# Dummy matmuls around the first two weight folds of an attention and feed-forward layer

**Profile.** How to read it: one execution, slowest core, us unless ns; L and a number is a source line. 1 busy time by engine, 2 the same in 40 slices (tenths; PEclk the granted TensorE clock), 3 DMA queues, 4 the chain that set the end, 5 groups by cost and what they waited for, 6 DMA issues and landing times.

```text
span 85.8 us, 1841 instructions; the slowest of 8 cores (84.7 to 85.8 us)
## 1 busy us (share of the span) xinstructions
PE 78.1 (91%) x632; PEld 71.3 (83%) x632; DVE 53.4 (62%) x190; ACT 44.5 (52%) x147; POOL 33.8 (39%) x70
## 2 busy tenths in 40 slices
PE   4999799999999999999999978999989999999900
PEld 4997799988978989799797845989959999999800
DVE  3445344664929679677696869645361798984450
ACT  4124344759497968869688697610111345631000
POOL 5004972163966390842407052002199970000220
PEclk9999999999999999999999999999999999999996
DMA  1979999998869131074322300700000000000011
GB/s 43 174 272 303 289 330 313 311 318 281 226 178 311 67 117 39 0 239 159 71 90 90 155 0 0 245 0 8 0 0 0 0 0 0 8 4 0 0 61 61
DMA packets 3755, 10.21 MB, mean 119 GB/s; under 512 B 417, under 2 KB 802, under 8 KB 3746
## 3 DMA queue, kind: packets, MB, share of 16 engines
q1 hardware_dynamic: 3744, 10.09, 38.6%
q10 hardware_dynamic: 2, 0.00, 0.0%
HBM read 9.83 MB, written 0.26 MB: 118 GB/s over the span
## 4 chain that ended last, share of the span: by engine, by line
PE 61%; ACT 11%; DVE 9%; DMA 8%; issue 4%; SPq 1%; POOL 1%; POOLq 1%
ACT prob L460 9%; DMA wa_raw<-wa_dram 8%; PE t_ps L298 5%; PE o_ps L313 4%; PE a_ps L262 4%; PE q_ps L248 4%; PE q_ps L247 4%; PE q_ps L246 4%; PE b_ps L323 3%; DVE prob L562 3%; PE s_ps L287 3%; PE s_ps L428 3%; PE t_ps L428 2%; PE s_ps L433 2%; PE t_ps L433 2%
## 5 line engine op out<-in xcount | busy, mean ns | idle before, releaser
L723 POOL TENSOR_SCALAR prob<-prob,rrow 128x128 f32<-128x128 f32 (+1 forms) x32 | 13.1, 425 | 20.7 <-DVE rrow L569 20.5
L460 ACT ACTIVATE prob<-prob,nmax 128x128 f32<-128x128 f32 (+1 forms) x32 | 14.2, 445 | 5.4 <-DVE nmax L562 5.4
L736 POOL TENSOR_TENSOR rstd<-vareps,mhalf 128x1 f32<-128x1 f32 x4 | 2.2, 550 | 20.6 <-DVE vareps L595 20.6
L562 DVE CUSTOM_DVE_ANT_0 prob<-s_ps,mask 128x128 f32<-128x128 f32 (+1 forms) x32 | 9.6, 354 | 0.2
L246 PE MATMUL q_ps<-xt_hi,a_hi 128*128 128x256 f32 x28 | 8.0, 287 | 0.0
L248 PE MATMUL q_ps<-xt_hi,a_lo 128*128 128x256 f32 x28 | 7.9, 282 | 0.0
L247 PE MATMUL q_ps<-xt_lo,a_hi 128*128 128x256 f32 x28 | 7.9, 282 | 0.0
L262 PE MATMUL a_ps<-wa_raw 128*128 128x64 f32 x56 | 7.1, 270 | 0.0
L298 PE MATMUL t_ps<-ident,prob 128*128 128x128 f32 x48 | 7.0, 282 | 0.0
L262 PEld LDWEIGHTS a_ps<-wa_raw 128*128 128x128 f32 x56 | 6.9, 192 | 0.1
L287 PE MATMUL s_ps<-kt,q 128*128 128x128 f32 x32 | 6.4, 281 | 0.1
(11 more groups left out here) (150 smaller groups left out, 238.9 us busy)
## 6 DMA issues: line engine op xcount, KB each, us to landing
wa_raw<-wa_dram SPq DMA_DIRECT2D x8, 448.0 KB, 7.0
ff_raw<-wff_dram SPq DMA_DIRECT2D x6, 512.0 KB, 4.5
wb_raw<-wb_dram SPq DMA_DIRECT2D x8, 320.0 KB, 4.0
xt<-xt_dram SPq DMA_DIRECT2D x1, 256.0 KB, 3.2
out_dram<-y SPq DMA_DIRECT2D x2, 128.0 KB, 1.9
wkvat<-wkva_dram SPq DMA_DIRECT2D x1, 128.0 KB, 2.5
line<-line_dram ACTq DMA_DIRECT2D x1, 0.8 KB
```

Source lines behind the costliest of these rows:

```text
L460: last = nc.scalar.activation(prob[:, i, h, cols], prob[:, i, h, cols], ACT.Exp, bias=nmax[:, i, h, t:t + 1], scale=-1.0, accum_out=rowsum ...
L562: last = nc.vector.tensor_tensor_reduce(out=prob[:, i, h, cols], in0=s_ps[h][:, cols], in1=mask[:, (1 - t) * P:2 * P], scale=-SCALE, scala ...
L723: last = nc.gpsimd.tensor_scalar(prob[:, i, h, cols], prob[:, i, h, cols], rrow[:, i, h, t:t + 1], 1.0, ALU.mult, ALU.mult)
```

**Old kernel.**

| what | us |
| --- | --- |
| median of 2 runs (87.49 to 87.65) | 87.57 |
| profiled execution, its own time | 87.55 |
| span of the slowest core in that execution (core 3) | 85.8 |
| spans of cores 0 to 7 | 85.7, 85.4, 85.6, 85.8, 85.5, 84.7, 85.0, 85.2 |
| PE busy in the span of core 3 | 78.1 (91%) |

**Reference program.**

```python
q = (x @ Wq.T)                        # 16 heads of 128 plain + 64 rotary
ckv = x @ Wkva.T                      # 64 compressed + 64 rotary key
kv = rms_norm(ckv[..., :64], w) @ Wkvb.T
q_pe, k_pe = rotary(q_pe), rotary(ckv[..., 64:])
scores = einsum('bhqd,bhkd->bhqk', q_full, k_full) * SCALE
attn = softmax(where(causal, scores, min))
x = layernorm(x + (attn @ v) @ Wo.T)
x = layernorm(x + (silu(x @ w_gate.T) * (x @ w_up.T)) @ w_down.T)
```

**Patch.** TensorE's program has nine dummies instead of five ahead of `fold_a(0)`, and five further ones between `fold_a(0)` and `fold_a(1)`. All of them write the bank `t_ps[0]`, as the five did. Nothing else differs.

```diff
             last.then_inc(ckv_done, 1)
+            keep_busy(9, t_ps[0])
+            fold_a(0)
             keep_busy(5, t_ps[0])
-            fold_a(0)
             fold_a(1)
             pe.wait_ge(c_ready, 1)
             pe.wait_ge(ident_ready, 1)
```

**Predicted.** The prediction took the load of the second block of weights on core 3 as the bound: second fold at about 9.3 instead of 9.14, work behind it 0.15 to 0.2 later, median up about 0.2 to 87.75 us, range 87.35 to 88.15.

**After the run.** Change in run time: +0.35%.

| | before | after |
| --- | --- | --- |
| median, us | 87.63 (42 runs) | 87.92 (43 runs) |
| ratio, 95% interval | | 1.0035 [1.0024, 1.0046] |
| profiled execution, its own time | 87.55 | 87.97 |
| spans of cores 0 to 7 | 85.7, 85.4, 85.6, 85.8, 85.5, 84.7, 85.0, 85.2 | 84.7, 85.7, 85.6, 85.9, 86.1, 86.2, 84.8, 85.6 |

The change costs 0.3 us. For these two kernels the ratios leave out the executions of 88.8 us or more, most of which, where their cores are on record, show one core with a lower mean granted clock: over all comparisons in this document 12 of 82 of the kernel before and none of 55 of the changed one, a difference that no trace here explains.

What follows compares the result with a forecast made beforehand.

Steps and rivals of the forecast that it cites:

- A hole hides some of the dummies: On core 3, TensorE idles 0.77 us before the second fold, awaiting weights; the nine added dummies fall there, not quite fitting.
- The size: On core 3 the second fold starts at about 9.3 instead of 9.14; the median rises by about 0.2, to 87.75 us.
- Core 5, which did not wait for the load, would lose 1 us and not matter: Core 5's second fold goes from 8.05 to about 9.1; its span, 1.1 us shorter than core 3's, does not set the time.
- slow side: A core that did not wait before could lose its full 1 us and become the slowest, at 88.1 us.
- Nothing to win in the clock: TensorE's granted clock is at its full 2.4 GHz in every slice but the last, so dummies gain nothing behind the folds.

**Why the prediction was right in size, and on what it was wrong.**

**The main cause.** The change costs 0.3 us (87.63 to 87.92, ratio 1.0035 [1.0024, 1.0046]) because TensorE now issues dummies past the moment at which its next real work could have begun, and TensorE works in program order. Before, one of two things set that moment. On six of eight cores the second fold waited for its load (0.21 to 0.91 us), and on five of them that set the first query. On the other three cores it was a chain of the other engines: from the compressed-key products through ScalarE, VectorE and GpSimd to `a_lo`, the low part of the first pair's weights, which the first query multiplies. Core 6 before, TensorE and GpSimd:
```profile
6.59 0.84 PE L253 MATMUL t_ps<-warm 128*128 128x256 f32 x5
7.67 0.71 POOL L751 TENSOR_TENSOR rms<-msq,mhalf 128x2 f32<-128x2 f32 x1 [5.48 <-DVE msq L624]
8.10 1.06 PE L262 MATMUL s_ps<-wa_raw 128*128 128x64 f32 x8
8.37 0.40 POOL L708 TENSOR_SCALAR a_hi<-wa_raw 128x256 fp32r<-128x256 f32 x1
8.86 0.73 POOL L711 TENSOR_TENSOR a_lo<-wa_raw,a_hi 128x256 fp32r<-128x256 f32 x1
9.73 0.36 PE L246 MATMUL q_ps<-xt_hi,a_hi 128*128 128x256 f32 x1 [0.33 <-POOL a_lo L711]
```
The first query comes 9.73 - 6.59 = 3.14 us behind the first dummy, and exactly as much on cores 1 and 5. With the change TensorE's own path is longer than either: in the profiled execution the second fold begins 2.63 to 2.74 us behind the first dummy, the first query 3.61 us behind it (3.61 to 3.82 over the cores), and no line shows a wait. In the two profiled executions the latest first query moved from 10.39 to 10.82 us, by 0.43, and the time from 87.55 to 87.97, by 0.42. A run with twice the dummies puts the price on a sum: 14 more dummies cost 1.65 us, 0.12 each, with the rest of the span unchanged at 75.2 to 75.4 us.

**A hole hides some of the dummies: right, but there are two holes.** With only the four extra ones ahead of the first fold the ratio was 1.0000 [0.9974, 1.0026], and seven of eight cores still waited 0.26 to 0.73 us for the load; with only the five between the folds it was 0.9988 [0.9956, 1.0019]. If every dummy cost its issue time these would have been 1.0055 and 1.007. The prediction knew only the wait for the load. The traces of both halves show the second hole: on the five cores in them whose lines show no wait for a load the first query came 3.14 to 3.30 us behind the first dummy, against 3.14 before the change and 3.61 with the whole of it. So either half alone fits, or nearly fits, into the wait for `a_lo`, and both together overrun it by 0.47 us. How much of this reaches the time depends on when the load lands. The whole change, repeated in a dozen runs on another chip, gave 1.0011 [0.9987, 1.0034]: the changed kernel took 87.92 us again, the kernel before 0.2 us more than in the first comparison. Later loads there would account for that, but no trace of the kernel before was taken on that chip, so it is not shown.

**The size: about right, partly by luck.** The prediction took core 3, with its first dummy at 6.50, and had the second fold at about 9.3, 0.15 to 0.2 late. The path from the first dummy to that fold is 2.63 us, not 2.8: the largest part of the difference is the first fold, taken as 0.95 from a fold that stood behind a wait, where one without a wait took 0.81. Starting at 6.50 the path ends at 9.13, which is just when the load had let the fold begin before (9.14): on those numbers the change would have cost nothing. The cost comes from what the prediction kept fixed, the moment at which the dummies begin. It ranged over the cores from 6.33 to 6.90 before and from 5.80 to 7.20 after, though nothing ahead of the dummies differs between the kernels. The kernel before could bear a late one. A core that began at 7.20 would have had its first query at about 7.20 + 3.14 = 10.34 us (an estimate from the 3.14 above), no later than the 10.39 that a load gave core 0. In the run with only the five dummies between the folds a core did begin even later, at 7.46, and its first query came 3.15 us behind. With the whole change the core that began at 7.20 had it at 10.82. The late cores, 3, 4 and 5 (7.00 to 7.20), are the three with the longest spans after the change, 85.9 to 86.2 us.

**Why these began late.** What comes ahead of the dummies, five earlier dummies and then the eight products for the compressed keys, took longer on them. Core 4 and core 0 after the change:
```profile
4.29 1.52 PE L253 MATMUL t_ps<-warm 128*128 128x256 f32 x5
5.61 1.83 PE L373 MATMUL t_ps<-wkvat,xt 128*128 128x128 f32 x8
```
```profile
4.26 0.89 PE L253 MATMUL t_ps<-warm 128*128 128x256 f32 x5
4.99 1.05 PE L373 MATMUL t_ps<-wkvat,xt 128*128 128x128 f32 x8
```
By operation, the weight loads of the eight products on core 4 and then on core 0 (duration in ns, least, median and most):
```profile
L373 PEld LDWEIGHTS t_ps<-wkvat,xt x8: 289/333/338, 5.5 to 6.9; 128*128 128x128 f32 x8
```
```profile
L373 PEld LDWEIGHTS t_ps<-wkvat,xt x8: 188/192/192, 4.9 to 5.7; 128*128 128x128 f32 x8
```
The same instruction takes 333 ns on one core and 192 on the other. 192 ns is what a weight load of the folds takes too, at the full clock. What it takes at the lower one shows a run in which the second load came late and the granted clock had fallen to 0.50:
```profile
L263 PEld LDWEIGHTS s_ps<-wa_raw x8: 286/333/333, 12.9 to 14.4; 128*128 128x128 f32 x8
```
That is again 333 ns. So core 4 was still at the lower clock through nearly the whole step, while core 0 was past it. The column of the granted clock reads 1.00 in both, so it does not show this first rise; only the durations do. The Trainium skill, on the page TensorE: Matmul & The Clock Gate, in the section What's actually happening, says that TensorE begins at the lower of its two clock levels and that the moment of the rise varies from run to run. The difference between these two cores, 333 and 192 ns in the same step of one execution, agrees with that.

**Core 5, which did not wait for the load, would lose 1 us and not matter: wrong in the 1 us, and in this execution wrong in the rest too.** Its second fold moved from 8.05 to 9.74 us, by 0.9 for the dummies and by 0.8 for a start that was later anyway. But its first query, which decides, had waited for `a_lo` before; it moved from 9.47 to 10.72, by 0.8 for the start and only 0.47 for the dummies. With the same start it would not have mattered, as forecast. With the later one it became the slowest core (84.7 to 86.2 us of span). Which core is slowest is not a property of the core but of an execution; the prediction read it off one. It had a loss of the full 1 us as its slow side, with 88.1 us; the slowest of the 43 runs after was 88.57.

**Nothing to win in the clock: right for the two profiled executions.** The prediction read the full clock off every slice of the page. For the first slices that reading was wrong: on core 3, where it was taken, the dummies' weight loads took 330 ns in the median up to 4.8 us and 189 ns from 6.5 us on, while the column read 1.00 throughout. Around the wait it holds: the granted clock reads 1.00 on every core up to 80 us in both kernels, and on core 3 before, the weight loads took 192 ns in the fold ahead of the wait and in the one behind it. But this does not show that dummies there never serve the clock. With no dummies around the folds one execution took 87.79 us, with the granted clock at 1.00 up to 80 us; four others took 88.95 to 90.48, each with at least one core whose mean granted clock was 0.956 to 0.980, and no trace shows where in them it fell. With no dummies and the second load put behind two others as well, TensorE stood idle for 2.5 to 4.0 us ahead of the second fold, the granted clock fell to about half on every core (0.50 to 0.56 over a stretch of 2 us), and on the slowest core the stretch from that fold to the end took 91.7 - 12.95 = 78.8 us, against 85.8 - 9.14 = 76.7 us on the slowest core before: about 2 us for the clock. In the kernel before, the waits for the loads are 0.91 us at most in the profiled execution. The same page of the Trainium skill, in the section Loop structure matters more than you think, has long waits for DMA between matmuls bring TensorE back to its lower clock; this run agrees, and the profiled execution of before, with its short wait, shows no fall. What the change is worth in an execution in which the load lands much later was not measured.

**What to carry to other kernels.**

Filler work in an in-order engine is free only until the last of the things that its next real work waits for is there. That can be a load, or another engine's result, here `a_lo`: look for the second hole as well, since it bounds both what the filler costs and what a saving could win. Take the length of the hole at its shortest, from the latest start of the filler and the earliest end of the wait, over all cores and more than one execution; the starts here ran from 5.80 to 7.20 us in one execution. If filler is there to hold the clock, size it against the longest idle stretch that a trace shows. In the traces here idle stretches of up to 0.9 us with the dummies, and of up to 1.7 us without them, left the clock alone, and those of 2.5 us and more did not.

**What was not expected of the hardware.**

The first rise of TensorE's clock came at different moments on the cores of one execution, and this made the same eight products take 1.83 us on one core and 1.05 on another while the granted clock read 1.00 on both. And the fall after a long idle stretch outlasted that stretch: behind 4.01 us of idle time the granted clock stayed at 0.50 for about 6 us on the slowest core (from 12 to 18 us), with TensorE busy from 12.95 us on.
